# Transformer layer with a mixture of experts on 8 cores: weight and x loads in rows of 8 KB in place of 4 KB, zeros and residual in rows of 4 KB

## What was changed

The DRAM tensors `wts` and `x4` are laid out anew on the host, so that each piece of 128 x 2048 elements lies as 128 rows of 2048 float32 (8 KB); the loads of weights and x then take one run of 2048 elements for each partition, where they took two of 1024. The transfers that write `wb` keep runs of 1024. The zeros of `xg` go in ten transfers of up to 128 rows of 4 KB (two rows of `xg` each) from a new tile of zeros inside rB, where there were 38 of 128 rows of 1 KB; they are issued when block 0 of x and the small constants may go, no longer after the last V product, and VectorE waits for them before it writes the part of rB that held the zeros. The residual goes in 16 transfers of 512 KB (rows of 4 KB) in place of 32 of 256 KB: four slots of 1024 columns for th 0 and two for th 1, where both had four slots of 512 columns.

```diff
-    wts = din("wts", (NBLK, 4, 2, 128, 1024))
-    x4 = din("x4", (4, 4, 2, 128, 1024))
+    wts = din("wts", (NBLK, 4, 128, 2048))
+    x4 = din("x4", (4, 4, 128, 2048))
...
+    zrow = hv(rB)[:, 12288:14336]
...
-    xr = [[rA[:, 12288 + i * 512:12288 + (i + 1) * 512] for i in range(4)],
-          [msl(1024 + i * 512) for i in range(4)]]
+    NXR = (4, 2)
+
+    def xr2(th, i):
+        if th:
+            return msl(1024 + (i % 2) * 1024, 1024)
+        return rA[:, 10240 + (i % 4) * 1024:10240 + (i % 4 + 1) * 1024]
+
+    def xr(th, oc):
+        return xr2(th, oc // 2)[:, (oc % 2) * 512:(oc % 2) * 512 + 512]
+
+    def xr_in(th, oc):
+        i = oc // 2
+        return s_xr[i % NXR[th]], 32 * th + 16 * (i // NXR[th] + 1)
...
     def wsrc(blk, q):
-        return wts.ap()[blk, q].rearrange("h p c -> p h c")
+        return wts.ap()[blk, q]
...
     def xsrc(b, q):
-        return x4.ap()[b, q].rearrange("h p c -> p h c")
+        return x4.ap()[b, q]
...
-        e.memset(zt[:], 0.0).then_inc(s_ini, 1)
+        e.memset(zt[:], 0.0)
+        e.memset(zrow, 0.0).then_inc(s_ini, 1)
...
             e.wait_ge(s_qx, n + 1)
+            if n == 24:
+                e.wait_ge(s_zero, 16 * -(-MAIN // 256))
             tt(e, sq(th, f), t1[i], t3[i], ALU.add).then_inc(s_sq, 1)
...
-            e.wait_ge(s_xr[oc % 4], 16 * (n // 4 + 1))
-            tt(e, y1(th, oc), bank[n % 3][:], xr[th][oc % 4],
+            e.wait_ge(*xr_in(th, oc))
+            tt(e, y1(th, oc), bank[n % 3][:], xr(th, oc),
                ALU.add).then_inc(s_y, 1)
...
             for q in range(4):
-                e.dma_start(two(slot[name][:, q * 2048:(q + 1) * 2048]),
+                e.dma_start(slot[name][:, q * 2048:(q + 1) * 2048],
                             wsrc(blk, q)).then_inc(loads[q][0], 16)
...
-                    e.dma_start(two(wbq(blk, q)), wsrc(blk, q)).then_inc(s_cast, 16)
+                    e.dma_start(two(wbq(blk, q)), two(wsrc(blk, q))).then_inc(s_cast, 16)
...
-        e.wait_ge(s_v, 16)
         e.wait_ge(s_ini, 4)
-        for r0 in range(0, MAIN, 128):
-            for a in (0, 512):
-                e.dma_start(xg.ap()[r0:r0 + 128, a:a + 512], zt[:]).then_inc(s_zero, 16)
-        for n in range(32):
-            th, oc = n // 16, n % 16
-            if n == 0:
+        for r0 in range(0, MAIN, 256):
+            n = min(256, MAIN - r0) // 2
+            e.dma_start(xg.ap()[r0:r0 + 2 * n, :].rearrange("(r a) c -> r (a c)", a=2),
+                        zrow[0:n, :]).then_inc(s_zero, 16)
+        for j in range(16):
+            th, i = j // 8, j % 8
+            if j == 0:
                 e.wait_ge(s_q, 28)
-            elif n == 16:
+            elif j == 8:
                 e.wait_ge(s_sq, 32)
-            if n >= 4:
-                e.wait_ge(s_y, n - 3)
-            e.dma_start(xr[th][oc % 4],
-                        x4.ap()[th, oc // 4, (oc % 4) // 2, :,
-                                (oc % 2) * 512:(oc % 2) * 512 + 512]
-                        ).then_inc(s_xr[oc % 4], 16)
+            if i >= NXR[th]:
+                e.wait_ge(s_y, 16 * th + 2 * (i - NXR[th]) + 2)
+            elif th:
+                e.wait_ge(s_y, 2 * i + 10)
+            e.dma_start(xr2(th, i),
+                        x4.ap()[th, i // 2, :, (i % 2) * 1024:(i % 2) * 1024 + 1024]
+                        ).then_inc(s_xr[i % NXR[th]], 16)
```

More of the change, by code:

```diff
@@ L1733, in over_gpsimd @@
                     for q in range(4):
-                        e.dma_start(two(slot["B0"][:, q * 2048:(q + 1) * 2048]),
+                        e.dma_start(slot["B0"][:, q * 2048:(q + 1) * 2048],
                                     wsrc(blk, q)).then_inc(f_ld[q], 16)
@@ L1768, in cast @@
                 for q in range(4):
-                    e.dma_start(two(wbq(blk, q)), wsrc(blk, q)).then_inc(s_cast, 16)
+                    e.dma_start(two(wbq(blk, q)), two(wsrc(blk, q))).then_inc(s_cast, 16)
         for q in range(4):
             cs = slice(q * 2048, (q + 1) * 2048)
-            e.dma_start(two(slot["D"][:, cs]), wsrc(0, q)).then_inc(WK[q][0], 16)
-            e.dma_start(two(slot["A2"][:, cs]), xsrc(2, q)).then_inc(XB[2][q][0], 16)
-            e.dma_start(two(slot["E"][:, cs]), wsrc(1, q)).then_inc(WV[q][0], 16)
+            e.dma_start(slot["D"][:, cs], wsrc(0, q)).then_inc(WK[q][0], 16)
+            e.dma_start(slot["A2"][:, cs], xsrc(2, q)).then_inc(XB[2][q][0], 16)
+            e.dma_start(slot["E"][:, cs], wsrc(1, q)).then_inc(WV[q][0], 16)
         for b in (3, 0, 1):
@@ L1778, in gpsimd @@
                 cs = slice(q * 2048, (q + 1) * 2048)
-                e.dma_start(two(slot[f"A{b}"][:, cs]),
+                e.dma_start(slot[f"A{b}"][:, cs],
                             xsrc(b, q)).then_inc(XB[b][q][0], 16)
@@ L1809, in ring @@
                     w, ld = CORE_W[what]
-                    e.dma_start(two(w), wsrc(CO0 + what // 4,
+                    e.dma_start(w, wsrc(CO0 + what // 4,
                                              what % 4)).then_inc(ld[0], 16)
@@ L1821, in ring @@
                     else:
-                        e.dma_start(two(w[:, q * 2048:(q + 1) * 2048]),
+                        e.dma_start(w[:, q * 2048:(q + 1) * 2048],
                                     wsrc(what[0], 2 * what[1] + q)
@@ L1830, in gpsimd @@
         e.wait_ge(s_flag, 1)
-        e.wait_ge(s_zero, 16 * 2 * -(-MAIN // 128))
+        e.wait_ge(s_zero, 16 * -(-MAIN // 256))
         reg = e.value_load(flg[0:1, 0:1])
@@ L2032, in _stage_weights @@
         w[EX0 + 2 * i + 1] = a.transpose(3, 0, 2, 1, 4).reshape(4, 128, 2048)
-    w = f(w.reshape(NBLK, 4, 128, 2, 1024).transpose(0, 1, 3, 2, 4))
     m = {"wts": w}
@@ L2081 @@
         b, half = c // 2, c % 2
-        xt = x[b].T.reshape(4, 2, 2, 128, 4, 512).transpose(4, 0, 1, 3, 2, 5)
+        xt = x[b].T.reshape(4, 4, 128, 4, 512).transpose(3, 0, 2, 1, 4)
         if half:
@@ L2085 @@
         im = dict(wmap)
-        im["x4"] = np.ascontiguousarray(xt).reshape(4, 4, 2, 128, 1024)
+        im["x4"] = np.ascontiguousarray(xt).reshape(4, 4, 128, 2048)
         in_maps.append(im)
```

## What the kernel has to compute

```python
# x: (4, 2048, 2048)
q, k, v = x @ Wq.T + bq, x @ Wk.T + bk, x @ Wv.T + bv      # 16 heads, 4 kv heads of 128
sq, sk = elu(q) + 1, elu(k) + 1
kv = einsum('bhsd,bhse->bhde', sk, v)                       # over all 2048 positions
attn = einsum('bhsd,bhde->bhse', sq, kv) / (sq . sum_s(sk) + 1e-6)
x = layernorm(x + attn @ Wo.T)                              # the residual
h = x @ down_w + down_b                                     # 2048 -> 1024
topv, topi = top_k(softmax(x @ router_w + router_b - 1e-7 * cost), 2)
out = sum over k, e: [topi_k == e] * softmax(topv)_k * (gelu(gelu(h) @ w1_e + b1_e) @ w2_e + b2_e)
out += 0.1 * (gelu(gelu(h) @ shared_w1 + b) @ shared_w2 + b)
x = layernorm(x + out @ up_w + up_b + gelu(x) @ core_w + core_b)
```

## Where the time went without the edit

| | |
|---|---|
| median of 3 runs | 1146.18 us (1146.11 to 1164.27) |
| span of the profiled execution, slowest core | 1143.1 us (cores: 1130.7 to 1143.1 us) |
| TensorE matmul busy | 1043.7 us, 91% |
| VectorE, ScalarE, GpSimd busy | 37%, 24%, 20% |
| DMA packets | 98,710, 203.19 MB, mean 178 GB/s |
| granted TensorE clock, mean by core | 0.973 to 0.982 |
| chain that ended last | PE 65%, DMA 22%, issue 5%, DVE 3%, ACT 2% |

### Its profile

How to read it: one execution, slowest core, us unless ns; L and a number is a source line. 1 busy time by engine, 2 the same in 40 slices (tenths; PEclk the granted TensorE clock), 3 DMA queues, 4 the chain that set the end, 5 groups by cost and what they waited for, 6 DMA issues and landing times.

```text
span 1143.1 us, 19460 instructions; the slowest of 8 cores (1130.7 to 1143.1 us)
## 1 busy us (share of the span) xinstructions
PE 1043.7 (91%) x7106; PEld 584.0 (51%) x7106; DVE 426.3 (37%) x677; ACT 279.1 (24%) x488; POOL 231.4 (20%) x324
## 2 busy tenths in 40 slices
PE   4899999999999989899889969988999998896996
PEld 1344444333434434446668746644657777653442
DVE  0243343645667885204531211221122221122486
ACT  0110033343232334345521101111111111112225
POOL 8010130102001121432213212211222222225000
PEclk9899999999999999999999989999999998998998
DMA  9999999999999999999999999999999999999916
GB/s 137 170 174 165 148 190 133 131 126 157 163 151 135 199 165 130 194 208 167 164 186 161 164 190 164 211 167 205 200 199 226 199 209 220 222 203 290 188 56 244
DMA packets 98710, 203.19 MB, mean 178 GB/s; under 512 B 7537, under 2 KB 12401, under 8 KB 98610
## 3 DMA queue, kind: packets, MB, share of 16 engines
q0 software_dynamic: 77824, 163.60, 89.3%
q1 hardware_dynamic: 20786, 38.25, 11.1%
HBM read 308.51 MB, written 44.30 MB: 309 GB/s over the span
## 4 chain that ended last, share of the span: by engine, by line
PE 65%; DMA 22%; issue 5%; DVE 3%; ACT 2%; POOL 1%; another core or an unknown queue 1%; ACTq 0%; DVEq 0%; POOLq 0%; SPq 0%
PE bk L155 63%; DMA rC<-wts 8%; DMA rE<-wts 5%; DMA rD<-wts 3%; DMA rS<-wts 3%; DMA rA<-x 2%; DMA ms<-x 2%; DVE rA L163 1%; PE bk L849 1%; ACT rB L159 1%; PE bk L777 1%; ACT ms L159 0%; DVE ms L163 0%; DVE rA L1492 0%
## 5 line engine op out<-in xcount | busy, mean ns | idle before, releaser
L159 ACT ACTIVATE rC<-bk,sml 128x192 bf16<-128x192 f32 (+3 forms) x160 | 76.8, 481 | 380.2 <-PE bk L155 378.8
L155 PE MATMUL bk<-rC 128*128 128x512 bf16 (+5 forms) x928 | 155.6, 325 | 10.9 <-DMA rC<-wts 9.2
L155 PE MATMUL bk<-rD,rB 128*128 128x128 bf16 x2048 | 122.3, 222 | 11.5 <-DMA rD<-wts 9.5
L155 PEld LDWEIGHTS bk<-rD,rB 128*128 128x128 bf16 x2048 | 119.1, 100 | 17.4 <-issue 16.0
L155 PEld LDWEIGHTS bk<-rC 128*128 128x128 bf16 (+1 forms) x928 | 87.3, 99 | 73.5 <-issue 24.6
L163 DVE TENSOR_TENSOR rA<-rA,bk 128x512 f32<-128x512 f32 x64 | 43.9, 687 | 180.1 <-PE bk L155 179.6
L155 PE MATMUL bk<-rE,rC 128*128 128x512 bf16 (+1 forms) x424 | 95.4, 379 | 6.0 <-DMA rE<-wts 2.7
L155 PE MATMUL bk<-rC,rE 128*128 128x192 bf16 (+3 forms) x608 | 82.6, 293 | 4.9 <-DMA rE<-wts 4.9
L155 PE MATMUL bk<-rD,rA 128*128 128x512 bf16 x256 | 63.1, 399 | 18.5 <-DMA rA<-x 18.5
L155 PEld LDWEIGHTS bk<-rC,rE 128*128 128x128 bf16 x608 | 55.5, 98 | 29.0 <-issue 6.6
L155 PEld LDWEIGHTS bk<-rE,rC 128*128 128x128 bf16 (+1 forms) x424 | 41.2, 99 | 56.0 <-issue 11.3
(11 more groups left out here) (153 smaller groups left out, 1259.4 us busy)
## 6 DMA issues: line engine op xcount, KB each, us to landing
rE<-wts POOLq DMA_DIRECT2D x62, 512.0 KB
rC<-wts POOLq DMA_DIRECT2D x62, 512.0 KB, 23.7
rD<-wts POOLq DMA_DIRECT2D x32, 512.0 KB, 28.9
wb<-wts POOLq DMA_DIRECT2D x32, 512.0 KB, 74.8
rS<-wts POOLq DMA_DIRECT2D x30, 512.0 KB, 34.7
rA<-x POOLq DMA_DIRECT2D x16, 512.0 KB, 49.2
yd<-ms SPq DMA_DIRECT2D x16, 512.0 KB, 9.4
out<-rA SPq DMA_DIRECT2D x32, 256.0 KB, 2.6
```

The source lines that it names most:

```text
L155: return e.matmul(o, lt, r, start=a, stop=z, skip_group_check=skip)
L159: return e.activation(o, i, f, **kw)
```

## Measured

Slower: a run takes 0.51% more time than it did.

The changed kernel is a little slower: a median of 1149.86 us against 1144.51 us (21 runs each), a ratio of 1.0051 with a 95% interval of 1.0033 to 1.0068. In some executions one die runs at a lower granted clock; the medians include them, the ratios do not.

What follows compares the result with a forecast made beforehand. The prediction took TensorE, busy 91% of the span, beside nearly always busy DMA engines, with 45 us of waits on transfers to win from. Giving back 6 us and nothing elsewhere made 1140 us, range 1119 to 1157.

Steps and rivals of the forecast that it cites:

- and nothing elsewhere: Whole kernel: beyond the 6 us from slightly better packets and the moved zeros, the change was to win or lose nothing.
- its way to a slower kernel: Residual's second half, two 512 KB slots: loads taking 26 us, three refills per slot adding 13 us each, about 1185 us.
- I give back 6 us of the 45 us: TensorE's four waits on x and weights, 45 us: 6 us won by slightly better packets and the moved zeros.
- 10 ns as its example: Software queue's converting loads: if 10 of 210 ns per packet were fixed, 28,672 fewer packets save each engine 18 us.
- the prediction's sum: Whole kernel: 6 us given back of TensorE's 45 us of waits, nothing elsewhere, so 1140 us.
- were put right: Zeros of `xg`: same bytes, moved to where TensorE has its data, freeing some DMA time before the 9.5 us wait.

## Afterwards

### Why the prediction was wrong

Forecast was 1140 us, slightly faster than before; measured was a ratio of 1.0051 (1.0033 to 1.0068), slightly slower. The time lay in the range, the sign was wrong. Two effects of about the same size nearly cancelled: one that the prediction had, and one that it put at nothing.

**The main cause** of the loss is the residual of the second half of the tokens, in two slots of 512 KB in place of four of 256 KB. VectorE, which adds the residual to the products of the output projection, needs a slot again about 8.3 us after its last use, and the reload takes about 11 us. So VectorE waits (11.4 us in the changed kernel, 4.5 us before), TensorE waits for its sums (9.3 us, 3.0 before), and the output projection ends 7.2 us later, all means of the eight cores. With nothing but the places of these loads changed, so that they could start early, the wait was gone, the projection ended 11.2 us earlier than in the changed kernel, and the ratio to the kernel before fell from 1.0051 to 0.9939 (0.9899 to 0.9979); a part of that goes beyond the change, since the wait of the kernel before went too. The residual's change by itself, beside the old rows, gave a ratio of 1.0095 (1.0057 to 1.0133).

**The step that failed is "and nothing elsewhere".** The prediction counted TensorE's waits on transfers and put the rest of the diff at nothing; that term was 6.3 us more of TensorE's waiting for VectorE. The prediction named the two slots as its way to a slower kernel, but with the wrong mechanism and size: a landing that doubles from 13 to 26 us, and 1185 us. The landing did not grow (11.3 us for 512 KB, 13.0 us for 256 KB). What changed is when a reload may begin. In a ring of two a reload must land within the use of the one other slot; this could have been checked before from VectorE's rhythm and the 13 us of a landing.

**"I give back 6 us of the 45 us" was about right.** On the slowest core of each profile TensorE's four waits on x and weights summed to 45.1 us before and 46.1 us after, but these are different cores; in the mean they fell from 47.0 to 40.0 us, so 7.0 us came back. With the longer rows put back, and zeros and residual left as changed, they summed to 48.3 us: the gain comes with the longer rows. In the profiled executions it shows between 601 and 789 us, where each of four kernels with the longer rows gained 9.0 to 11.1 us on the kernel before, and three without them 0.1 to 2.4 us. In the times it does not stand clear of the noise: without the longer rows the ratio was 1.0085 (1.0054 to 1.0115), with them 1.0051 (1.0033 to 1.0068). The packets did become cheaper: two converting packets of 173 ns became one of 324 ns, 6% less, about 22 ns saved for each packet less, and the software queue was busy 38 us less on each engine. The prediction had offered 10 ns as its example and 28,672 packets; it was 22 ns and 32,768. Not all of the saved DMA time could be used: between 420 and 500 us, behind the late projection, the DMA engines stood partly idle (share 0.74, 1.02 before). With the residual's places mended and the same rows, the share there was 0.94, so most of that idleness came from the late projection. That the loads which were next waited there for slots that TensorE had not freed is likely, but not shown.

**The price of longer packets for short ones is not in the prediction's sum.** It took doubled packets only as a way for the residual to land late. The longer rows by themselves, with zeros and residual as before, made the kernel 3.8% slower (1.0347 to 1.0413): the zeros, 38 transfers in rows of 1 KB on SyncE's queue, went out over 126.7 us in place of 78.1, the residual behind them came late, and VectorE once waited 41.9 us for it. The queues here share packets one for one, not bytes: while the zeros went out, each engine moved 3.3 packets per us of the software queue and 3.1 of SyncE's before, and 1.8 of either with the longer rows. So a packet that takes 324 ns in place of 173 ns costs the other queue, with its rows of 59 ns, its share. The Trainium skill, DMA: Bandwidth & Descriptors, section Queues, rings and completion order, says that an engine goes round-robin between its queues a whole packet at a time; the 1.62 times longer stretch agrees with equal turns, which give 1.65 by these times (an estimate), but no run here shows the single turns, nor how many rows go in one.

**The zeros** were put right: no difference by themselves (0.9956 to 1.0020). What the prediction did not see is that they are what makes the longer rows bearable. With longer rows and new zeros together, and the old residual, the ratio was 1.0065 (1.0025 to 1.0104) in place of 1.0380. The parts of this change do not add: the residual's new form costs 0.95% beside the old packets and nothing that can be told beside the long ones (1.0051 against 1.0065), since the old form then waits in the first half too (16.9 us on the core shown, for loads that land in 19.6 us in place of 12.3).

**What stays open**: how gain and loss make 0.5%. In the profiled executions they cancel for the mean core, which ends 0.3 us earlier than before, while the slowest ends later. One execution of each kernel is too few to follow 0.5%, and whether the rest is an uneven split between the cores is not shown. In two comparisons on one chip the mean core did move with the slowest: with the residual alone changed they ended 10.3 and 10.7 us later than in the kernel before, with the places changed beside long rows and new zeros 8.3 and 5.6 us earlier.

### What to carry to other kernels

Before a ring of buffers is made coarser, compare two times from the profile: from the last use of a slot to its next need, and from issue to landing; the same bytes in half as many slots can wait although the load is no slower (here 8.3 us against 11 us). Longer packets on one DMA queue can slow the short rows of another queue on the same engines, as they did with SyncE's here, so look for the short rows that something waits for (here a residual behind zeros in one queue) and lengthen or move them first. Where a stage ends late, cheaper transfers behind it can end as idle DMA time; look at the DMA share right behind it. And take a wait over all cores before saying what became of it: two slowest cores, with 45.1 and 46.1 us, hid a gain of 7.0 us.

### What the runs showed of the hardware

A converting packet that reads 8 KB took 324 ns (median) where one that reads 4 KB took 173 ns, so little of it is fixed; yet with the longer rows alone SyncE's rows of 1 KB lost two fifths of their rate between 150 and 200 us (50 to 29 GB/s landed on that queue), while the two queues went on moving packets one for one. A write of `wb` whose access pattern still named two runs of 1024 went in the long rows as soon as its source was contiguous: 32,768 packets fell away, which is all 256 converting issues.
